# Perceiver block on Trainium2: context halves split at two steps, and the work around the end of the cross attention reordered

### Which function is being tuned?

```python
x = x + xattn(layernorm(x), ctx, ctx)    # 16 heads of 64; Wq, Wk, Wv: 512 x 1024, Wo: 1024 x 512
x = x + attn(layernorm(x))               # self attention in each 64 rows, 16 heads of 32, rope; four 512 x 512 weights
x = x + moe(layernorm(x))                # top 2 of 8 experts, 512 -> 2048 -> 512, gelu

# xattn, for one of 16 sequences (b) and one head
k = ctx[b] @ Wk + bk ; v = ctx[b] @ Wv + bv
p = softmax(q @ k.T / 8) ; o = p @ v
out = layernorm(concat(o) @ Wo + bo + residual) * gamma + beta
```

### What does the change do?

The two halves of the next context are fetched and split at steps 3 and 5 of a batch, and ScalarE does it at the end of the step, after the probabilities' copy. The values of the last pairs are projected at steps 125 to 127, two pairs at a step, so that steps 128 and 129 hold two of the first self-attention projections and the third follows the loop. The weights of the self attention are all loaded ahead of the last four Wo loads. The four groups of the last row tile move from rounds 0, 0, 1 and 1 to rounds 1, 2, 3 and 4; its norm and its transposes move from rounds 2 to 4 to rounds 5 and 6. The transposes of row tile 6 move from round 0 to round 1. The reading back of `x1` gets a semaphore of its own for each of the last two row tiles.

```diff
         def ctx_split_at(n):
-            return n % 8 == 3 and n < NS - 8
+            return {3: 0, 5: 1}.get(n % 8) if n < NS - 8 else None
+        def values_at(n):
+            return {NS - 3: (NS - 5, NS - 4), NS - 2: (NS - 3, NS - 2), NS - 1: (NS - 1,)}.get(n, (n - 2,) if 2 <= n < NS - 3 else ())
...
-        for key in [("wa", c) for c in range(2, 6)] + [("wo", NBURST - 4), ("wa", 6), ("wa", 7)] + [("wo", NBURST - 4 + c) for c in range(1, 4)]:
+        for key in [("wa", c) for c in range(2, 8)] + [("wo", NBURST - 4 + c) for c in range(4)]:
...
# TensorE, cross attention
-                if 0 <= n - 2 < NS:
-                    project_v(n - 2)
-                if NS <= n:
+                for m in values_at(n):
+                    project_v(m)
+                if NS <= n < NS + 2:
                     project(0, n - NS)
...
+            project(0, 2)
...
# TensorE, self attention
                 if i == 0:
-                    c_product(NBURST - 4)
                     project(1, 0)
-                    c_turn(NT - 2)
                     project(1, 1)
                 if 1 < i < NT:
                     project(i, 0)
-                    if i == 4:
-                        c_turn(NT - 1)
                     project(i, 1)
+                    if i <= 4:
+                        c_product(NBURST - 5 + i)
                 if d_on(i, 1):
                     turn_p(i - 1, 0)
                     turn_p(i - 1, 1)
+                if i == 1:
+                    c_turn(NT - 2)
+                elif i == 6:
+                    c_turn(NT - 1)
...
-                if i == 1:
-                    c_product(NBURST - 2)
...
-                if i == 0:
-                    c_product(NBURST - 3)
...
-                if i == 1:
-                    c_product(NBURST - 1)
                 if i < NT - 1:
                     d_scores(i)
+                if i == 1:
+                    c_product(NBURST - 4)
...
# ScalarE, cross attention
-                    if ctx_split_at(n):
-                        if b:
-                            s.wait_ge(v_psum, n - 3)
-                        ctx_high(b + 1)
                     s.wait_ge(k_psum, n + 1)
...
                     s.activation(PT[m % HALF][:], bank[6], ACT.Copy).then_inc(pT_done, 1)
+                if ctx_split_at(n) is not None:
+                    if b:
+                        s.wait_ge(v_psum, NJ * b)
+                    ctx_high(b + 1, ctx_split_at(n))
                 if wo_split_at(n):
                     wo_high((n - 18) // 4)
...
# GpSimd, cross attention
-                if ctx_split_at(n):
-                    ctx_low(n // 8 + 1)
+                if ctx_split_at(n) is not None:
+                    ctx_low(n // 8 + 1, ctx_split_at(n))
```

More of the change, by code:

```diff
@@ L202, in perceiver_block @@
         for n in range(NS):
-            if ctx_split_at(n):
-                for c in range(2):
-                    number["ctx", n // 8 + 1, c] = 14 + len(number)
+            if ctx_split_at(n) is not None:
+                number["ctx", n // 8 + 1, ctx_split_at(n)] = 14 + len(number)
             if wo_split_at(n):
@@ L247, in perceiver_block @@
         c_vectors_in = sem("c_vectors_in")
-        ya_in, xc_in, x1_out, x1_in = (sem(n) for n in ("ya_in", "xc_in", "x1_out", "x1_in"))
+        ya_in, xc_in, x1_out = (sem(n) for n in ("ya_in", "xc_in", "x1_out"))
+        x1_in = [sem(f"x1_in{h}") for h in range(3)]
         c_psum, c_sum, ya_stat, ya_pow, c_norm = (sem(n) for n in ("c_psum", "c_sum", "ya_stat", "ya_pow", "c_norm"))
@@ L316, in sync_program, with fetch_ctx @@
             load_x(3)
[L318 to L322, removed]
+            def fetch_ctx(b, c):
+                fetch(ctx_load(b, c), a["ctxT"][b, :, 2 * c:2 * c + 2, :])
+            fetch_ctx(0, 0)
+            fetch_ctx(0, 1)
             for first, src in ((L_WK, "Wk"), (L_WV, "Wv")):
@@ L354, in sync_program @@
                     sp.dma_start(lists[b * WIDE:(b + 1) * WIDE, :], a["spare_rows"]).then_inc(spares_in, 16)
-                if ctx_split_at(n):
-                    fetch_ctx(b + 1)
+                if ctx_split_at(n) is not None:
+                    fetch_ctx(b + 1, ctx_split_at(n))
                 if wo_split_at(n):
@@ L369, in sync_program @@
                     fetch_attention(1)
-            for t in range(2, 6):
-                fetch_attention(t)
+            fetch_attention(2)
+            fetch_attention(3)
             sp.wait_ge(v_psum, NS)
@@ L379, in fetch_x1 @@
                 sp.wait_ge(x1_out, 16 * (t + 1))
-                sp.dma_start(x1[:, t, :], x1_rows[t * P:(t + 1) * P]).then_inc(x1_in, 16)
+                sp.dma_start(x1[:, t, :], x1_rows[t * P:(t + 1) * P]).then_inc(x1_in[max(t - NT + 3, 0)], 16)
             for v in range(3):
                 fetch_bias(v)
-            first_residual(NT - 1)
-            fetch_wo(NBURST - 4)
+            for t in range(4, 8):
+                fetch_attention(t)
             fetch_bias(3)
@@ L388, in sync_program @@
                 fetch_x1(t)
[L389 to L392, removed]
+            first_residual(NT - 1)
+            fetch_wo(NBURST - 4)
             sp.dma_start(brb[:], a["br"].partition_broadcast(P)).then_inc(r_in, 16)
@@ L396, in sync_program @@
                 sp.dma_start(dst[:], a[name]).then_inc(e_in, 16)
+            fetch_wo(NBURST - 3)
             fetch_x1(NT - 2)
-            for k in range(NBURST - 2, NBURST):
-                fetch_wo(k)
+            second_residual(NT - 1)
+            fetch_wo(NBURST - 2)
+            fetch_wo(NBURST - 1)
             fetch_x1(NT - 1)
@@ L566, in c_product @@
                 pe.wait_ge(o_lo, min(k + 4, NS // HALF))
-                if k > NBURST - 4:
+                if k >= NBURST - 4:
                     pe.wait_ge(nxT_lo, NT - 1)
+                if k >= NBURST - 3:
                     pe.wait_ge(c_sum, k)
+                if k >= NBURST - 2:
+                    pe.wait_ge(slot_step, 3 * (k - NBURST + 3))
                 low = Olo[(2 * t + i // 2) % 3]
@@ L575, in c_turn @@
                 pe.wait_ge(nx_done, t + 1)
-                pe.wait_ge(c_sum, min(4 * t + 5, NBURST))
-                if t == NT - 1:
-                    pe.wait_ge(slot_step, 6)
+                if t < NT - 2:
+                    pe.wait_ge(c_sum, 4 * t + 5)
+                elif t == NT - 2:
+                    pe.wait_ge(o_lo, NS // HALF)
+                elif t == NT - 1:
+                    pe.wait_ge(slot_step, 12)
                 transposes(bank[7], [xc[:, k * P:(k + 1) * P] for k in range(KD)]).then_inc(nxT_psum, 1)
@@ L652, in turn_x2 @@
                     pe.wait_ge(slot_step, 3 * t)
-                else:
-                    pe.wait_ge(c_sum, NBURST)
-                if t == 2:
+                if t <= 2:
+                    pe.wait_ge(c_sum, NBURST - 2 + t)
+                elif t == 4:
                     pe.wait_ge(nxT_lo, NT)
@@ L986, in vector_program @@
             build_qbd(0)
-            for n in range(NS + 2):
+            for n in range(NS + 1):
                 if n < NS:
@@ L1003, in vector_program @@
                     v.tensor_reduce(smn[:, r:r + 1], Pr[m % 2][:], AX, ALU.max, negate=True).then_inc(s_max, 1)
-                if n >= 2:
-                    evict_v(n - 2)
+                for unit in values_at(n):
+                    evict_v(unit)
                 if 1 <= n <= NS:
@@ L1146, in vector_program @@
                     d_out(i - 2)
+                if i == 6:
+                    c_shift(NT - 1)
                 if d_on(i, 1):
@@ L1154, in vector_program @@
                     norm_x2(i - 2)
[L1155 to L1158, removed]
                 if d_on(i, 0):
                     d_rope(i, 0)
[L1161 to L1166, removed]
+                if i == 5:
+                    c_scale(NT - 1)
                 if i == NT + 1:
@@ L1171, in vector_program @@
                     d_bias(i, 1)
+                    if 2 <= i <= 4:
+                        c_add(NBURST - 5 + i)
                     d_rope(i, 1)
                 if i == 0:
-                    nxT_low(NT - 2)
+                    c_scale(NT - 2)
+                    o_low(NS // HALF - 1)
+                if i == 6:
+                    nxT_low(NT - 1)
                 if d_on(i, 0):
@@ L1182, in vector_program @@
                 if i == 0:
-                    c_add(NBURST - 3)
+                    c_shift(NT - 2)
                 if i == 1:
-                    c_add(NBURST - 2)
+                    nxT_low(NT - 2)
                 if d_on(i, 1):
                     o2_low(i - 1)
-                if i == 1:
-                    c_add(NBURST - 1)
                 if d_on(i, 2):
@@ L1196, in vector_program @@
                     d_max(i, 1)
+                if i == 1:
+                    c_add(NBURST - 4)
                 if i == NT + 1:
@@ L1279, in xnT_high, with ctx_high @@
                 s.activation(xnT[0][:, :, t * P:(t + 1) * P], src, ACT.Copy).then_inc(xnT_hi, 1)
```

(59 more changed lines are left out.)

### What did one profiled run look like?

How to read it: one execution, slowest core, us unless ns; L and a number is a source line. 1 busy time by engine, 2 the same in 40 slices (tenths; PEclk the granted TensorE clock), 3 DMA queues, 4 the chain that set the end, 5 groups by cost and what they waited for, 6 DMA issues and landing times. The chain is left out here.

```text
span 1821.2 us, 27774 instructions
## 1 busy us (share of the span) xinstructions
PE 1650.2 (91%) x10730; PEld 1383.3 (76%) x10730; DVE 1185.7 (65%) x2028; ACT 978.7 (54%) x1822; POOL 359.7 (20%) x266
## 2 busy tenths in 40 slices
PE   7999889899889889889998996898499999999987
PEld 6788778778778778777777884677388788888876
DVE  4477667667667667766766774678577647647852
ACT  5666565655556555655655662344455435535631
POOL 4201120210211111112012024165601102102101
PEclk9999999999899899899999998899799999999899
DMA  6581120220210210111111115111476626627721
GB/s 231 182 119 36 59 70 13 76 70 24 76 59 24 76 59 30 70 59 47 54 59 47 53 48 175 59 66 49 153 246 202 178 93 190 183 94 207 230 63 20
DMA packets 60893, 175.22 MB, mean 96 GB/s; under 512 B 10996, under 2 KB 11380, under 8 KB 60192
## 3 DMA queue, kind: packets, MB, share of 16 engines
q1 hardware_dynamic: 45712, 143.97, 23.1%
q0 software_dynamic: 15024, 29.09, 7.5%
HBM read 155.63 MB, written 53.54 MB: 115 GB/s over the span
## 5 line engine op out<-in xcount | busy, mean ns | idle before, releaser
L437 PE MATMUL psum<-Wv,ctx 128*128 128x512 f32 x1536 | 393.8, 408 | 0.0
L437 PE MATMUL psum<-ctx,Wk 128*128 128x512 f32 x1536 | 384.6, 399 | 0.0
L994 DVE SCALAR_TENSOR_TENSOR kT<-psum,bkc,kT 64x512 fp32r<-64x512 f32 x256 | 192.0, 750 | 261.3 <-ACT kT L1371 256.9
L437 PEld LDWEIGHTS psum<-Wv,ctx 128*128 128x128 f32 x1536 | 306.9, 200 | 67.7
L437 PEld LDWEIGHTS psum<-ctx,Wk 128*128 128x128 f32 x1536 | 279.3, 188 | 55.2
L437 PE MATMUL psum<-xgT,Wh 128*128 128x224 f32 (+5 forms) x1536 | 248.4, 314 | 17.0 <-issue 9.8
L437 PEld LDWEIGHTS psum<-xgT,Wh 128*128 128x128 f32 x1536 | 226.0, 195 | 35.8 <-issue 14.5
L785 PE MATMUL psum<-Wh,hs 128*128 128x512 f32 x981 | 245.4, 395 | 0.3 <-DVE hs L1231 0.3
L1381 ACT ACTIVATE Pr<-Pr,smn 128x512 f32<-128x512 f32 x128 | 92.6, 723 | 241.7 <-DVE smn L1003 241.7
L1371 ACT ACTIVATE kT<-psum,bkc 64x512 fp32r<-64x512 f32 x256 | 174.6, 682 | 85.8 <-PE psum L437 82.5
L1581 POOL TENSOR_TENSOR Wo<-raw,Wo 128x1024 fp32r<-128x1024 f32 x32 | 76.6, 2392 | 667.4 <-ACT Wo L1268 667.4
(11 more groups left out here) (151 smaller groups left out, 2046.7 us busy)
## 6 DMA issues: line engine op xcount, KB each, us to landing
raw<-in_W SPq DMA_DIRECT2D x128, 512.0 KB, 4.2
expert_rows<-in_spare_rows SPq DMA_DIRECT2D x16, 1042.0 KB, 6.2
raw<-in_ctxT SPq DMA_DIRECT2D x32, 512.0 KB, 3.7
raw<-in_Wo SPq DMA_DIRECT2D x32, 512.0 KB, 4.0
xg<-expert_rows POOLq DMA_DIRECT2D x32, 256.0 KB, 5.8
out_x<-x SPq DMA_DIRECT2D x12, 256.0 KB, 2.4
xs<-in_x SPq DMA_DIRECT2D x4, 512.0 KB, 6.1
raw<-in_Wq SPq DMA_DIRECT2D x4, 512.0 KB, 6.7
```

Source lines behind the costliest of these rows:

```text
L437: mm = pe.matmul(dst, l, r, start=n == 0, stop=n == len(pairs) - 1)
L994: v.scalar_tensor_tensor(k[other, :], bank[n % 2][own, :], bkc[own, j:j + 1], k[own, :], ALU.add, ALU.subtract).then_inc(k_lo, 1)
```

### What were the times without the change?

| | before |
|---|---|
| timed runs, median | 1842.65 us |
| timed runs, lowest and highest | 1836.66, 1849.1 us |
| the profiled execution's own time | 1823.0 us |
| its span in the trace | 1821.2 us |
| mean granted TensorE clock | 0.948 of full speed |
| TensorE busy | 1650.2 us (91%) |
| VectorE busy | 1185.7 us (65%) |
| ScalarE busy | 978.7 us (54%) |
| GpSimd busy | 359.7 us (20%) |

### Faster or slower?

The edit saved 5.9% of the run time.

| | before | after |
|---|---|---|
| median of the timed runs | 1840.89 us (4 runs, 1836.66 to 1849.1) | 1732.88 us (4 runs, 1729.74 to 1736.64) |
| ratio, 95% interval | | 0.9409 (0.937 to 0.9448) |
| profiled execution, its own time | 1823.0 us | 1729.74 us |
| its span | 1821.2 us | 1727.9 us |
| mean granted TensorE clock | 0.948 | 0.973 |

The change takes 108.0 us off the median. The two profiled executions differ by only 93.3 us in both time and span, and by their stages the cross attention gained 108.6 us and the self attention lost 15.9 us.

A forecast was written before the change was run, and what follows sets the result against it. The prediction took TensorE to bound the cross attention, stalled by the context split's load and slowed by the half clock: 113 - 6 + 12 = 119 us off 1842.65 us gives 1724 us, between 1700 and 1758 us 8 times in 10.

The forecast's parts named there:

- What bounded the cross attention: Cross attention: TensorE sets the pace but idles at the scores behind the second context half's load, 14 times, 70.9 us.
- The half clock as a second loss: Cross attention, value products and scores after each stall: half-level clock loses some 3.0 us each time, 42 us in all.
- the rival: Cross attention: sustained load causes the half clock, 0.93 throughout; with split stalls of 5 us a batch, 1850 us; no separate chance.
- ScalarE's two split steps: Cross attention: ScalarE falls behind at steps with splits, costing TensorE up to 1 us a batch, counted as 6 us.
- the 107 us counted for this stage: Cross attention: 113 us gained from the stalls and the half clock, minus 6 us for ScalarE's split steps.
- The self attention, counted as a gain of 12 us: Self attention: waits go and half-clock time shortens, but VectorE gets more load in full rounds; 12 us net gain.
- the two waits of 12.2 us for Wo's low part: Self attention: TensorE's two waits, 12.2 us, claimed to go as their groups move into rounds full of TensorE work.
- The sum: Whole kernel: 113 - 6 + 12 = 119 us off the median of 1842.65 us, giving 1724 us.

### Why was the prediction right, and where a step of it was wrong?

**What bounded the cross attention: right, and the main cause.** TensorE idled 70.9 us at the scores because ScalarE, holding the keys of its step back, waited for the second context half to land. That load could start only when GpSimd had written Wo's low part and so freed the raw buffer. The kernel before shows it within one trace: the 13 context splits with Wo's split just ahead waited 67.4 us for the load, and the one at step 11, with no Wo split ahead, waited for nothing. After the change the scores waited 0.3 us. With the context part of the change alone (the halves split at two steps, at the step's end) the kernel took 1735.6 us against 1839.8 us, a ratio of 0.9434 (0.9412 to 0.9457); the whole change's is 0.9409 (0.937 to 0.9448), and the two intervals overlap. With everything but that part it took 1842.3 us, a ratio of 1.0011 (0.9995 to 1.0026).

**It is the time given to the load, not the place of the work.** With the halves at two steps but still ahead of the keys, ScalarE's 1.04 us of splitting stood in front of the keys and the scores waited 0.9 us in the whole stage (1739.3 us). With both halves behind one another at the end of one step, the next keys stood behind 2.00 us of splits and the scores waited 1.0 us in all (1735.9 us): there the later place alone gave the load its time. What the kernel before could not absorb was the wait of 5.21 us on top of the splits. An estimate from its trace: the 13 stalls of TensorE add up to 70.6 us and ScalarE's waits for the load to 67.4 us, so the splits themselves account for about 3 us.

**The half clock as a second loss: right, but sized too high.** I added 42 us, 3.0 us in each of 14 stalls, for products at half clock behind a stall. The wait list holds 13 long stalls, and one of under 0.3 us at the end of the stage that I had counted with them, so the term should have read 13 times 3.0, 39 us. Two groups measure it: the value products went from 393.8 to 368.9 us and the scores from 86.7 to 79.1 us, together 32.5 us, with the same number of products. That is 2.5 us a stall: the 3.0 us were read from one batch, where the 12 value products behind the stall took 5.31 us, and behind another stall they took 4.51 us. Waits of 72.2 us (72.5 less 0.3, the stage's first steps included) and these 32.5 us make 104.7 us. The profiled cross attention, from the first keys to the end of the last weighing, became 108.6 us shorter; 4.9 us of that are the third projection of the self attention with its wait, which the change moved behind that weighing, and about 2 us of new waits around it go the other way. The granted clock was 0.93 from 700 to 900 us before. After the change TensorE is busy without a break from 100 to 940 us at 1.00, so the rival, by which sustained load itself lowers the clock, is refuted for this kernel (length, busy times of TensorE, its weight loads, VectorE, ScalarE and GpSimd, then the clock):

```profile
100.00:940.00 840.00, 840.00 (x5515) 697.22 (x5514) 645.08 (x1103) 555.28 (x1027) 142.31 (x73) 1.00 0.21 64
```

Of the clock the Trainium skill says, in "TensorE: Matmul & The Clock Gate", Part 1, that "the default state is throttled, and activity releases the throttle"; by that rule, the traces agree: 1.00 over these 840 us of unbroken work.

**ScalarE's two split steps, counted as 6 us: mis-sized, nothing was lost.** I let each batch lose up to 1 us as the split steps pile up behind Wo's. ScalarE does fall behind, but with as much as 2.00 us of splits ahead of the keys the scores waited only 1.0 us in the whole stage, and with the change as made 0.3 us, so the term was near 0. That the 107 us counted for this stage came so close to the 104.7 us above is luck in part: 9.5 us too much for the half clock and 6 us deducted for nothing largely cancel.

**The self attention, counted as a gain of 12 us: the step that failed.** I took the two waits of 12.2 us for Wo's low part as saved. With all of the change but the context part the kernel took 1842.3 us against 1839.8 us, no difference that could be measured. The waits moved and others took their place, as these waits of TensorE from 1000.5 to 1202.5 us of the changed kernel show:

```profile
...
PE psum L447 <- issue: 7.7, 2, 4.0
PE psum L718 <- issue: 6.6, 13, 1.0
PE psum L442 <- POOL Wo L1589: 5.4, 2, 2.7
PE psum L442 <- POOL Wa L1589: 3.2, 1, 3.2
PE psum L447 <- DVE ya L972: 3.0, 2, 2.6
```

In rounds 3 and 4 the group is reached before its low part is there, 5.4 us in all. ScalarE starts the high part of round 3's group at 1055.06, but ahead of its low part GpSimd's program has the scatter of a row tile to the lists of two experts, for which it stood 18.35 us until VectorE had the slots, and a power:

```profile
1061.25 1.07 POOL L1663 DMA_INDIRECT expert_rows<-nx,slot  x1 [18.35 <-DVE slot L1118]
1062.63 1.25 POOL L1663 DMA_INDIRECT expert_rows<-nx,slot  x1 [0.30 <-issue]
1063.90 0.58 POOL L1593 TENSOR_TENSOR rstd<-rstd,mhalf 128x1 f32<-128x1 f32 x1
1064.45 2.33 POOL L1589 TENSOR_TENSOR Wo<-raw,Wo 128x1024 fp32r<-128x1024 f32 x1
```

The transposes of the routed rows share their bank with the groups and with the late transposes of row tile 7, now in the same rounds: they wait 3.0 us for a group's sum, and 3.95 us in round 6. That second wait has no cause named here, but in the profile with the halves ahead of the keys the same wait is put down to the low part of `nxall` (4.0 us, ended by VectorE); before the change it was 2.0 us. The projection at the end of the cross attention waits 3.2 us for its low part instead of 2.0 us, and the last weighing and transposes wait 2.0 us where they waited for nothing. So 12.2 us less 5.4 us saved, 6.8 us, are set against about 8 us of new or longer waits; TensorE's waits for the probabilities, 13.5 us before, were 10.9 us. This account comes from single profiles and is an estimate.

**The base.** The first profile of the kernel before took 1823.0 us, less than any of its timed runs, and 17 us of that lay in the self attention: 185.7 us there, 202.2 us when the same kernel was profiled again, 201.6 us with the whole change, 203.8 us with the context part alone. Read against the first profile, the change seems to cost the self attention 16 us; against the second it costs nothing (202.2 and 201.6 us), and the 201.6 us hold the third projection and its wait besides, about 6 us that the 202.2 us do not. From the first keys to the last count of the router, which holds the same work in both, the kernel with the context part alone took 1142.0 us and with the whole change 1137.3 us, while without the context part the rest of the change took 1252.7 us against 1251.0 us: about 5 us less in one pair and 2 us more in the other, so no gain of 12 us shows in either. The sum was subtracted from the timed median, 1842.65 us, and not from the profiled time, which kept this out of the forecast.

The forecast of 1724 us was 9 us below the measured 1732.9 us: the context part brought 104 us where 113 less 6 were counted, and the 12 us of the self attention did not come. These 15 us shrink to 9 since the whole change took 2.7 us less than the context part alone, within the intervals, and since the median that the sum started from, 1842.65 us of three runs, lies 2.9 us above that of the later 13.

### What carries over to other kernels?

When one engine waits for a load in the middle of its program, look at what frees the load's buffer: here a second engine's reading of an unrelated weight, one step earlier, set the time of the context's load, and asking for the loaded data later, two steps on or at the end of the same step, hid all of it. The Trainium skill asks in "Trainium Kernel Development and Optimization", Best Practices, to "Overlap DMA with compute" by double buffers; two buffers were there and this trace shows that the order in which they are freed and asked for decides. Each stall of 5 to 6 us on TensorE cost nearly half as much again here, 2.5 us of half clock behind it. And a wait that is taken away in one round of a software pipeline is only saved if the engine that ends it is not in order behind other work in the round to which it moves.

### What did the runs show that was not expected?

The small products of the self attention (64 of 64x64) run in one piece in all eight rounds of the first profile of the kernel before, 0.86 us at full clock. In every other profile, the second one of the same kernel among them, they run in pieces in three to five of the rounds, with idle gaps of 0.3 to 1.1 us. A stretch at the half clock follows some. Nothing in the profile explains them ("issue"); no run here tried to, and the cause stays open. The gaps add up to 7.1 us in the second profile of the kernel before and to 6.6 us (13 gaps) in the changed kernel, about as much with or without the change. One profile of a kernel can be 1% short of the timed runs, most of it in one stage (here 17 us of a stage of 202 us): its own time beside the timed runs is what gives it away.

In the changed kernel the seeds of the output are stored in a burst. They stand in SyncE's program behind the reading back of the last row tile of `x1`, which GpSimd now stores in round 5 and no longer in round 2: that read is issued at 1116.56, and eight stores follow by 1124.0, where the kernel before spreads them from 1171.1 to 1222.2 us. From 1120 to 1140 us the 16 DMA engines are busy for 0.63 of the time:

```profile
1120.00:1140.00 20.00, 15.51 (x131) 12.59 (x130) 14.62 (x39) 9.21 (x40) 10.51 (x11) 0.84 0.63 223
```

TensorE is busy for 15.51 of these 20 us; with the context part alone, and no burst, it was busy for 18.74 of them at a DMA share of 0.15. The rounds do not fall alike in the two kernels, and whether the burst has a part in the difference was not tried.
